# One source tile of every block fetched row by row on ScalarE's queue in place of an indirect DMA

### What does this kernel compute?

```python
h = maximum(layernorm(x), 0)
node_t = h @ W_node + b_node               # 6250 x 256, one table row for each node
edge_t = edge_attr_128 @ W_edge + b_edge   # 206250 x 256
messages = node_t[src] * edge_t            # a gather of 206250 rows of 1 KB
aggregated = segment_sum(messages, dst, num_segments=6250)
out = x + aggregated @ W_out + b_out
```

### What does the change do?

Tile 23 of every block but the first (turn c = 1, the last tile of its first half) no longer comes from GpSimd. Its 128 rows are loaded one by one, issued from ScalarE's queue one block ahead, four behind each seed, with the row numbers read into registers eight at a time from a small buffer that the queue also fills. The rows land in two buffers in turn. VectorE multiplies the two tiles of that pair in two instructions of half the width, and waits for the 128 loads ahead of the second. Room is made by laying `settle_at` into `out_sb`. ScalarE also waits for the node table to be stored before its first block.

```diff
-            def seed_block(b):
+            def load_act_indices(b, z):
+                act.dma_start(act_idx[:, z, :], src_act[bass.ds(b, 1), :]).then_inc(act_idx_loaded[z], 16)
+
+            held = [None]
+
+            def fetch_rows(z, first, rows):
+                for n in range(first, first + rows):
+                    if n % 8 == 0:
+                        held[0] = nc.values_load_multi_w_load_instructions(
+                            act_idx[0:1, z, n:n + 8], engines=[nc.scalar.engine], min_val=0, max_val=N - 1,
+                            skip_runtime_bounds_check_because="src holds row numbers of x")[1]
+                    act.dma_start(act_rows[z][n:n + 1, :], node_table[bass.ds(held[0][n % 8], 1), :]
+                                  ).then_inc(act_landed[z], 16)
+
+            def seed_block(b, z, turns):
                 done = not (isinstance(b, int) and b < 2)
+                last = isinstance(b, int) and b == NBLK - 1
+                act.wait_ge(act_idx_loaded[1 - z], 16 * turns)
+                act.sem_inc(act_idx_seen, 1)
+                if not (isinstance(b, int) and (b == 0 or last)):
+                    load_act_indices(b + 2, z)
                 for c in range(4):
                     for j in range(8):
                         seed(4 * b + c, j)
+                        if not last:
+                            fetch_rows(1 - z, 32 * c + 4 * j, 4)
                         if (c, j) == (0, 1):
                             raw_roots(b)
...
-            def gather_block(b):
+            def gather_block(b, by_act):
                 for c in range(4):
                     pool.wait_ge(idx_staged, 4 * b + c + 1)
-                    gather(b, c, 0)
+                    gather(b, c, 0, 7 if c == 1 and by_act else 8)
                     gather(b, c, 1, 8 if c < 3 else 6 if isinstance(b, int) and b == 0 else 5)
...
+                elif (c, u, r) == (1, 1, 1) and hand_turn:
+                    z, turns = hand_turn
+                    nc.vector.tensor_tensor(msg[:, q, 0, :], ps_E[q][:, 0, :], gathered[:, s, 2 * q, :], ALU.mult)
+                    dve.wait_ge(act_landed[z], 16 * P * turns)
+                    nc.vector.tensor_tensor(msg[:, q, 1, :], ps_E[q][:, 1, :], act_rows[z], ALU.mult).then_inc(msg_ready, 1)
...
-            seed_block(0)
-            seed_block(1)
-            with act.Fori(2, NBLK) as b:
-                seed_block(b)
+            act.wait_ge(h_ready, NPAIR + 1)
+            load_act_indices(1, 1)
+            load_act_indices(2, 0)
+            for z in range(4):
+                act.wait_ge(node_stored[z], 16 * stores_in(z))
+            seed_block(0, 0, 1)
+            seed_block(1, 1, 1)
+            with act.Fori(1, NBLK // 2) as q:
+                seed_block(2 * q, 0, q + 1)
+                seed_block(2 * q + 1, 1, q + 1)
+            seed_block(NBLK - 1, 0, NBLK // 2 + 1)
```

More of the change, by code:

```diff
@@ L5, with gnn_program @@
 QUAD = 4 * TE
-def gnn_program(nc, x, src, src_raw, src_hand, dst, base, edge, w_node, b_node, w_edge, b_edge, w_out, b_out, out):
+def gnn_program(nc, x, src, src_raw, src_hand, src_act, dst, base, edge, w_node, b_node, w_edge, b_edge, w_out, b_out, out):
     import concourse.bass as bass
@@ L75, in gnn_program @@
         hand = sb("hand", [P, 2, D])
+        act_hand = sb("act_hand", [P, D])
+        act_rows = [x_ring[:, 2, 3, :], act_hand[:]]
+        act_idx = x_ring[0:1, 1, 3, :].bitcast(I32).rearrange("a (z p) -> a z p", z=2)
         hand_idx = x_ring[0:1, 2, 2, :].bitcast(I32).rearrange("a (z p) -> a z p", z=2)
@@ L93, in gnn_program @@
         out_sb = sb("out_sb", [P, 2, D])
-        settle_at = sb("settle_at", [1, 16 * (NBLK + 1)], I32)
+        settle_at = out_sb[0:1, :, :].rearrange("p t d -> p (t d)").bitcast(I32)[:, 0:16 * (NBLK + 1)]
         early = x_ring[0:1, 3, :, :].rearrange("p t d -> p (t d)")[:, 0:8 * IT].rearrange("p (a k) -> p a k", a=2)
@@ L184, in gnn_program @@
         hand_idx_loaded = [sem(f"hand_idx_loaded{z}") for z in range(2)]
+        act_idx_loaded = [sem(f"act_idx_loaded{z}") for z in range(2)]
+        act_landed = [sem(f"act_landed{z}") for z in range(2)]
+        act_idx_seen = sem("act_idx_seen")
         hand_landed = [sem(f"hand_landed{z}") for z in range(2)]
@@ L340, in _ @@
                       allow_small_or_imprecise_dtypes=True).then_inc(iota_set, 1)
-            pool.iota(settle_at[:], pattern=[[PER, NBLK + 1], [0, 16]], base=-PER, channel_multiplier=0
+            pool.iota(settle_at, pattern=[[PER, NBLK + 1], [0, 16]], base=-PER, channel_multiplier=0
                       ).then_inc(consts_set, 1)
@@ L363, in gather @@
                                             ).then_inc(rows_landed[s][j // 4], 16)
-            def gather_block(b):
+            def gather_block(b, by_act):
                 for c in range(4):
                     pool.wait_ge(idx_staged, 4 * b + c + 1)
-                    gather(b, c, 0)
+                    gather(b, c, 0, 7 if c == 1 and by_act else 8)
                     gather(b, c, 1, 8 if c < 3 else 6 if isinstance(b, int) and b == 0 else 5)
-            gather_block(0)
+            gather_block(0, False)
             with pool.Fori(1, NBLK) as b:
-                gather_block(b)
+                gather_block(b, True)
             pool.wait_ge(idx_staged, IT)
@@ L621, in landed @@
             def landed(b, c, s, h):
+                if (s, h) == (0, 1):
+                    if isinstance(b, int) and b == 0:
+                        return 64 * c + 64
+                    return 240 * b + (64 * c + 80 if c == 0 else 64 * c + 64)
                 if (s, h) == (1, 1):
@@ L959, in _ @@
                         ).then_inc(last_mm, 1)
-_INS = ["x", "src", "src_raw", "src_hand", "dst", "base", "edge", "w_node", "b_node", "w_edge", "b_edge", "w_out", "b_out"]
+_INS = ["x", "src", "src_raw", "src_hand", "src_act", "dst", "base", "edge", "w_node", "b_node", "w_edge", "b_edge", "w_out", "b_out"]
 def by_tile(rows, tiles, pad):
@@ L991 @@
     src_hand[:blocks] = src_cols.reshape(128, blocks + 1, 64)[:, :blocks, 61].T
+    src_act = np.zeros((blocks + 2, 128), src.dtype)
+    src_act[:blocks] = src_cols.reshape(128, blocks + 1, 64)[:, :blocks, 23].T
     edge = np.zeros((tiles * TE, k), edge_attr.dtype)
@@ L994 @@
     edge = edge.reshape(tiles // TPG, TPG * TE, k).transpose(0, 2, 1)
-    values = (x_rows, src_cols, src_raw, src_hand, by_tile(dst, tiles, -1), dst[::QUAD].reshape(1, quads), edge,
+    values = (x_rows, src_cols, src_raw, src_hand, src_act, by_tile(dst, tiles, -1), dst[::QUAD].reshape(1, quads), edge,
               L0_gnn_W_node, L0_gnn_b_node, L0_gnn_W_edge, L0_gnn_b_edge, L0_gnn_W_out, L0_gnn_b_out)
```

### What did one profiled run look like?

One profiled execution on the slowest core, in us unless ns is written; L12 is line 12 of the kernel. 1 busy time (PEld: TensorE's weight loads), 2 busy tenths in 40 slices (PEclk: granted clock), 3 DMA queues, 4 the chain that ended last, 5 costly groups with the idle time before them and its releaser, 6 DMA issues.

```text
span 2021.1 us, 45477 instructions
## 1 busy us (share of the span) xinstructions
PE 1728.7 (86%) x10471; PEld 1564.2 (77%) x10471; DVE 936.4 (46%) x2131; ACT 584.7 (29%) x1027; POOL 1510.4 (75%) x1598
## 2 busy tenths in 40 slices
PE   7789788898898898898898898898898888888897
PEld 6678777787787787787787787787787787777786
DVE  6454444444444354454454444444444444444443
ACT  6522222233232232232232232232222222222221
POOL 7677777777777777777777777777777777777775
PEclk9889998899999899998999999999999999999999
DMA  9755555555555555555555555555555555555553
GB/s 300 243 160 170 154 171 168 169 155 169 175 164 171 164 175 170 167 173 169 165 174 170 165 174 170 165 166 178 164 165 180 164 164 177 166 166 169 166 181 117
DMA packets 132890, 348.14 MB, mean 172 GB/s; under 512 B 33483, under 2 KB 51150, under 8 KB 132686
## 3 DMA queue, kind: packets, MB, share of 16 engines
q0 software_dynamic: 76224, 208.24, 34.9%
q1 hardware_dynamic: 50206, 132.09, 20.0%
q10 hardware_dynamic: 6256, 6.03, 0.9%
HBM read 333.41 MB, written 12.82 MB: 171 GB/s over the span
## 4 chain that ended last, share of the span: by engine, by line
SPq 29%; PE 23%; issue 19%; DMA 13%; POOL 11%; DVE 3%; DVEq 1%; ACT 0%; POOLq 0%; ACTq 0%
SPq L285 19%; POOL gathered L360 11%; PE ps_E L856 10%; PE ps_A L870 9%; DMA e_sb<-in_edge 7%; SPq L281 6%; DMA gathered<-node_table,src_stage 4%; SPq L273 2%; DVE msg L647 1%; PE ps_B L897 1%; DMA x_ring<-in_x 1%; PE ps_E L830 1%; DVEq L651 1%; SPq L301 0%; DMA x_ring<-in_src_hand 0%
## 5 line engine op out<-in xcount | busy, mean ns | idle before, releaser
L360 POOL DMA_INDIRECT gathered<-node_table,src_stage x1538 | 1459.5, 949 | 477.6 <-issue 419.1
L856 PE MATMUL ps_E<-we_sb,e_sb 128*128 128x256 f32 x3224 | 926.1, 412 | 230.7 <-DMA e_sb<-in_edge 217.7
L870 PEld LDWEIGHTS ps_A<-sel,msg 128*128 128x128 f32 x6448 | 895.9, 202 | 112.3 <-issue 52.1
L870 PE MATMUL ps_A<-sel,msg 128*128 128x80 f32 x6448 | 871.8, 281 | 42.8 <-DVE msg L647 40.5
L432 ACT COPY ps_E<-bias 128x512 f32<-128x512 f32 x802 | 472.9, 590 | 1383.3 <-DVE msg L647 1356.9
L856 PEld LDWEIGHTS ps_E<-we_sb,e_sb 128*128 128x128 f32 x3224 | 587.9, 202 | 303.6 <-issue 193.5
L647 DVE TENSOR_TENSOR msg<-ps_E,gathered 128x512 f32<-128x512 f32 x757 | 518.0, 684 | 386.4 <-DMA gathered<-node_table,src_stage 237.9
L656 DVE TENSOR_TENSOR aggT<-aggT,ps_A 128x160 f32 x403 | 129.6, 322 | 575.5 <-PE ps_A L870 544.9
L616 DVE TENSOR_TENSOR sel<-ps_I,rel 128x320 f32<-128x320 f32 x403 | 193.7, 481 | 50.0 <-issue 45.6
L347 POOL DMA_INDIRECT raw<-in_x,src_early x50 | 47.4, 949 | 15.1 <-issue 15.1
L897 PE MATMUL ps_B<-wn_sb,hT_sb 128*128 128x256 f32 x200 | 52.9, 411 | 0.0
(11 more groups left out here) (69 smaller groups left out, 271.5 us busy)
## 6 DMA issues: line engine op xcount, KB each, us to landing
e_sb<-in_edge SPq DMA_DIRECT2D x202, 512.0 KB
hand<-node_table SPq DMA_DIRECT2D x3072, 1.0 KB
gathered<-node_table,src_stage POOLq DMA_INDIRECT x1538
x_ring<-in_x SPq DMA_DIRECT2D x12, 512.0 KB, 6.8
node_table<-msg SPq DMA_DIRECT2D x24, 256.0 KB, 5.1
x_ring<-in_x SPq DMA_DIRECT2D x23, 256.0 KB
out<-out_sb ACTq DMA_DIRECT2D x23, 256.0 KB, 2.8
raw<-in_x,src_early POOLq DMA_INDIRECT x50
```

Of the source, the lines that this page charges most:

```text
L360: pool.indirect_dma_start(out=gathered[:, s, j, :], out_offset=None, in_=node_table, in_offset=bass.IndirectOffsetOnAxis(ap=src_stage[:, c ...
L856: last = nc.tensor.matmul(ps_E[j % 4][0:TE, t, :], e_sb[:, (j // 4) % 2, c * TE:(c + 1) * TE], we_sb[:], start=False, stop=True, skip_grou ...
L870: last = nc.tensor.matmul(ps_A[u % 2][:, h, 0:WIN], msg[0:TE, j % 4, t, h * P:(h + 1) * P], sel[0:TE, u % 2, 2 * r + t, :], start=(r == 0 ...
```

### How long did it take before?

| | before |
|---|---|
| time, median of 3 runs | 2023.95 us (2022.52 to 2026.24) |
| the profiled execution: its time, its span | 2023.01 us, 2021.1 us |
| granted TensorE clock, mean | 0.932 of full speed |
| PE busy | 1728.7 us (86%) |
| POOL busy | 1510.4 us (75%) |
| DVE busy | 936.4 us (46%) |
| ACT busy | 584.7 us (29%) |
| chain that ended last, largest shares | SPq 29%, PE 23%, issue 19%, DMA 13%, POOL 11% |

### Faster or slower?

The kernel now needs 0.51% less time.

| | before | after |
|---|---|---|
| time, median of 11 runs each | 2023.35 us (2019.44 to 2026.85) | 2011.45 us (2008.20 to 2020.55) |
| ratio after to before, 95% interval | | 0.9949 (0.9939 to 0.9960) |
| the profiled execution: its time, its span | 2023.01 us, 2021.1 us | 2010.38 us, 2008.6 us |
| POOL busy | 1510.4 us | 1488.7 us |
| ACT busy | 584.7 us | 583.2 us |

What follows compares the result with a forecast made beforehand. The prediction took ScalarE's queue, at 77 to 78 us a block (between 73 and 82), as the limit above GpSimd's 75.6 us. Losing about 1 us a block, some 26 us, gave 2050 us, range 1994 to 2150 us.

Steps and rivals of the forecast that it cites:

- the other outcome: Whole kernel: the change makes it faster, about 1998 us; chance of faster by over 0.2% was 0.36.
- the ceiling of the gain: GpSimd in the blocks: one tile fewer in each of 24 blocks, at 1.26 us each, saves at most 30 us.
- ScalarE's queue needs about 73 us a block: ScalarE's queue: 66 us for 128 rows, 5 us for 32 seeds, some 2 us for other copies, store and index load.
- The register loads may wait out the copy ahead of them: ScalarE's queue: each of 16 register loads a block waits 0.59 us for a copy, making 82 us a block.
- I take the middle, 77 to 78 us: ScalarE's queue a block, between 73 and 82 us: above GpSimd's 75.6 us, losing about 1 us a block, some 26 us.
- a wait of 0.59 us: ScalarE's queue: the time each of 16 register loads a block might wait for the copy ahead of it.
- the low sum: ScalarE's queue with register loads that do not wait for copies: 73 us a block, just below GpSimd's 75.6 us.
- the high one: ScalarE's queue with each of 16 register loads waiting 0.59 us for the copy ahead: 82 us a block.
- A seed is on TensorE's path: ScalarE's queue: seeds cannot be issued early, and time waiting for a message is unusable; no separate size given.
- the other copies: ScalarE's queue: copies besides the seeds, priced with the store and the index load at some 2 us a block.
- This other side: Whole kernel: register loads don't wait, 73 us fit beneath GpSimd's 75.6 us, most of 30 us is kept, about 1998 us.

### Why was the prediction wrong?

The prediction was 2050 us, 26 us slower than before; the kernel became 12 us faster. The time lies in the range of 1994 to 2150 us only because its low end belonged to the other outcome.

The main cause of the measured outcome: GpSimd's indirect DMAs set the time of the kernel before, and the change took 24 of them away. With that saving alone undone and all of ScalarE's row loads kept, the kernel took 2021.66 us, against 2023.68 us for the kernel before beside it. Of the 30 us that the 24 gathers were worth, 12 came through; two further limits, each within one per cent of GpSimd's old block of 76 us, kept the other 18: SyncE's queue (76.0 us a block without ScalarE's row loads), and a copy on ScalarE that came late behind the row loads and for which VectorE stops (76.6 us a block with SyncE's queue relieved).

- *GpSimd is the tightest engine of the blocks, at 1.26 us a tile, and the ceiling of the gain is 30 us.* Right. Relieving SyncE's queue of an eighth of its single rows, or issuing a block's first edge load earlier, gave the kernel before nothing (2026.09 and 2020.88 us). With the two other limits out of the way the changed kernel took 1991.47 us, about 30 us less.
- *ScalarE's queue needs about 73 us a block, as SyncE's queue does for the same rows.* Right in its parts: two seeds and eight rows took 4.31 us, 69 us a block, with some 2 us of other work and a stall of 3.5 us at the loop's end in every second block.
- *The register loads may wait out the copy ahead of them; "I take the middle, 77 to 78 us: ScalarE's queue becomes the limit".* This is the step that failed. Rows behind a register load started 0.91 us after the copy's start, others 0.14 us: the difference, 0.77 us, is no more than the register load cost on SyncE's queue (0.95 us between an edge load's end and the first row), and there is no sign of a wait of 0.59 us on top: two seeds and eight rows came to 4.31 us, where the low sum had 4.4 and the high one 5.0. The low sum was the true one, about 73 us beneath the 75 us of GpSimd, so the queue's own pace did not become the limit; a middle between a sum read from rows and an extra wait that no row showed was no estimate. With GpSimd doing all of its gathers the row loads cost nothing (2021.66 us), and without them the changed kernel took the same as with them, 2011.04 us.
- *A seed is on TensorE's path, and the queue cannot use the time in which it waits.* The seeds were not what hurt: with the two limits out of the way the kernel took 1991.47 us with the row loads behind its seeds and 1992.70 us without them. What ScalarE's queue held was another item in the same queue, which the prediction had put among "the other copies": the copy of a block's finished sums, for which VectorE stops. It came late behind the rows, and VectorE's wait for it went from 30.6 to 153.7 us. With that copy made by VectorE and all row loads kept, the kernel took 2004.76 us, 7 us less than as changed.
- *If the 73 us fit, most of the 30 us is kept, about 1998 us.* This other side was the right direction, and too large. It left out SyncE's queue, which the prediction had measured (8.89 us from edge load to edge load) only to price a row. Eight such turns are 71 us a block, and with a wait for a message and further loads between them the block of that queue took 76.0 us in the run without ScalarE's row loads, where the queue has 47% of the chain that ended last. GpSimd's block had come down from 61 x 1.25 = 76 us to 60 x 1.25 = 75 us, so SyncE's was next. With the copy on VectorE and SyncE's queue relieved as well, the kernel fell from 2004.76 to 1991.47 us; without the row loads, the same relief took it from 2011.04 to 1992.70 us. So both limits are shown, each by a pair of runs that differ in it alone.

The two limits don't add up. SyncE's queue relieved alone made the changed kernel slower, 2023.15 us, with GpSimd's idle time at 498.4 us in place of 486.2 us; the late copy held it there, since with the copy on VectorE the same kernel took 1991.47 us. Why the copy costs 32 us when the edges come early and 7 us when they come late is not shown. A likely reading is that a late edge load makes VectorE wait anyway, in time that ScalarE's queue uses to catch up. TensorE's clock has a part of unknown size: behind a stop of VectorE it fell to half, and its mean was 0.915 with SyncE's queue relieved alone and 0.951 with the copy on VectorE as well. But it isn't the whole: without the row loads and with SyncE's queue relieved it was 0.935, and the time was the same 1992.70 us. The stall of 3.5 us at the end of ScalarE's loop is not the main cause of the late copy, since VectorE waited 6.41 us in a block without it ahead and 7.79 us in the block before, which has it; it was not taken away alone.

The Trainium skill, page "DMA: Bandwidth & Descriptors", section "Issuing engines are not separate DMA queues", says that starting DMAs on several engines at once only saves the sequencer's time to initiate them, which is usually small beside the DMA itself. This case agrees with the first half: the same rows were fetched, and the gain is GpSimd's time to issue them. For the second half, no trace here gives the time of a single-row DMA itself; but small issues added up: four took 1.41 us of ScalarE's queue, and 128 of them with the seeds 69 us of a 76 us block.

### What carries over to other kernels?

Taking work from the engine that sets the time gives only the distance to the next limit, so price every queue that paces the stage, also those that the change doesn't touch: here GpSimd's block went from 76 to 75 us, SyncE's queue stood at 76.0, and 12 of 30 us came through. The row loads put on ScalarE's queue cost nothing by themselves, since they fitted between its work (1991.47 us with them and 1992.70 us without, with both other limits relieved); look at what else in that queue another engine waits for, and move that item (2011.45 to 2004.76 us here) ahead of or out of the rows. Where two limits lie close together, relieving one alone can show nothing or even a loss (2011.04 us without the row loads, 2023.15 us with SyncE's queue relieved, against 2011.45); only relieving both showed what the first saving was worth.

### What did the runs show of the hardware?

- Four single-row loads of 1 KB with their row numbers in registers took 1.41 us of ScalarE's queue. They started 0.14 us behind the start of a copy, which ran on meanwhile: 0.59 us each with the rows or without.
- The end of ScalarE's loop cost 3.5 us in the changed kernel (1000.31 to 1003.82 us), in which the queue issued nothing. Without the row loads the next index load was issued 0.05 us after the last copy (994.63 to 994.68 us), and there was no such stall one block later either. The page counts 304 packets on the instruction queue with the row loads, 192 without them and 191 in the kernel before; whether these packets are the cause was not tested.
- GpSimd issued an indirect DMA every 1.25 us, with 128 single-row loads a block on ScalarE's queue and without: 948 to 952 ns each in every run, and 0.30 us between where nothing else held it.
- After a stretch in which TensorE was nearly idle (0.37 of 3 us busy) its granted clock was 0.50 for 5 us (its lower level, 1.2 GHz), and eight matmuls took 2.00 us in place of 1.01 us.
